# Query and key stacks in two float32r parts, two heads side by side in TensorE's rows

### What does this kernel compute?

```python
def _attention(x, W_q, W_k, W_v, W_o):
    q, k, v = split(x @ W_q.T), split(x @ W_k.T), split(x @ W_v.T)
    attn = softmax(0.25 * einsum('bnqd,bnkd->bnqk', q, k), axis=-1)
    o = einsum('bnqk,bnkd->bnqd', attn, v)
    return o.transpose(0, 2, 1, 3).reshape(b, l, dm) @ W_o.T
x = x + a_alpha * _attention(_ada_rmsnorm(x, ...), W_q, W_k, W_v, W_o)
x = x + f_alpha * _swiglu(_ada_rmsnorm(x, ...), gate_w, hidden_w, out_w, out_b)
...
```

### What was edited?

The stacks become float32r in two parts: 48 rows for each head, with 2 rows for the parts of the maxima (50 instead of 99). Two heads lie in one tile, the even one from row 0, the odd one from row 64, and the matmuls of such a pair go to different rows of TensorE and to neighbouring PSUM banks. One exponential and one reduction of maxima then work on two banks (1024 elements). The maxima of attention go through banks 0 and 1 alone, where they used 0 to 3, in 16 units over the first 10 steps; the lead uses 6 and 7 as before, as one pair. The split of q and k loses its middle part on ScalarE and one VectorE operation. The split of the maxima moves from VectorE to GpSimd, and the turning of the rows of groups 2 and 3 from steps 4 and 8 to steps 6 and 11. Not shown below are small moves of constants and of other banks.

```diff
-STACKED = ((0, 0, 1, 1, 0, 2), (0, 1, 0, 1, 2, 0))
+
+STACKED = ((0, 0, 1), (0, 1, 0))
 STACK = len(STACKED[0]) * HD
+HALF = P // 2
+PAIRS = HEADS // 2
+GP = G // 2
 LEAD = 8
+
+UNITS = (2, 2, 1, 2, 2, 1, 2, 2, 1, 1)
+ROWS_AT = {6: 2, 11: 3}
 SOFTMAX_SCALE = 0.25
...
     f["loads"](b)
     attn = f["attention"](b)
-    take(attn, LEAD)
+    take(attn, 10)
     nn = f["norm_next"](n) if more else idle(0)
     alternate(6, (attn, 1), (nn, 1))
     run(nn)
-    take(attn, HEADS - LEAD - 6)
-    qk0 = f["qk_next"](n, 0, (2, 3)) if more else idle(0)
+    qk0 = f["qk_next"](n, 0, (0, 1)) if more else idle(0)
     qk1 = f["qk_next"](n, 1, (6, 7)) if more else idle(0)
     nv = f["v_next"](n, (7, 6)) if more else idle(0)
-    lead = f["maxima_lead"](n, (6, 7)) if more else idle(0)
+    lead = f["maxima_lead"](n, (6,)) if more else idle(0)
     fin, hyp = f["attn_out"](b), f["hyper_slice"](b)
...
     f["out_bias"](b)
     take(ffn, 5)
-    alternate(4 * FC - 8, (ffn, 1), (lead, 1))
+    alternate(2 * FC - 4, (ffn, 1), (lead, 1), (ffn, 1))
     f["table"](ACT.Gelu)
...
     take(l1, 2)
     run(qk1)
-    alternate(2, (l1, 2), (lead, 2))
+    alternate(2, (l1, 2), (lead, 1))
     alternate(4, (l1, 2), (lead, 1))
...
             return nc.dram_tensor(name, shape, dt, kind="Internal").ap()

-        qk_dram = dram("qk_parts", (2, 3, D, T), BF16)
+        qk_dram = dram("qk_parts", (2, 2, D, T), F32)
         rows_dram = dram("rows", (B, NR * D), F32)
...
             Gh = sb("Gh", [P, KC, T], F32R, s)
             Gl = sb("Gl", [P, KC, T], F32R, s)
-            QT = sb("QT", [P, 2, 3, T], BF16, s)
-            QR = sb("QR", [P, T], F32, s)
+            QT = sb("QT", [P, 2, 2, T], F32R, s)
         with ExitStack() as s:
             ROWV = sb("ROWV", [P, 4 * D], F32, s)
+            ones = sb("ones", [P, P], F32, s)
         with ExitStack() as s:
...
             def rows_turned(b, g, k):

-                into = psum[0:3 * G, k, :].bitcast(BF16)[:, 0:T]
-                pe.wait_ge(*max_parts.at(b, (g, 3)))
+                pe.wait_ge(*max_parts.at(b, (g, 1)))
                 bank(k)
                 for t in range(TT):
-                    tr = pe.transpose(into[:, t * P:(t + 1) * P], NMp[:, t, :, :].rearrange("p q j -> p (q j)"), ident16[:, :])
+                    tr = pe.transpose(psum[0:2 * G, k, t * P:(t + 1) * P],
+                                      NMp[:, t, :, :, :].rearrange("p e q j -> p (e q j)").bitcast(F32), ident[:, :])
                 tr.then_inc(*max_turned.up(b, g))
                 free[k] = max_rows.at(b, g)

+            def maxima(b, pair, t, k):
+
+                bank(k)
+                bank(k + 1)
+                for e in range(2):
+                    rows = slice(HALF * e, HALF * e + STACK)
+                    pe.matmul(psum[:, k + e, :], QS[rows, pair, t * P:(t + 1) * P], KS[rows, pair, :], start=True, stop=True,
+                              tile_position=(HALF * e, 0)).then_inc(*max_summed.up(b, (pair, t, e)))
+                free[k] = free[k + 1] = max_reduced.at(b, (pair, t))
+
             def maxima_lead(n, banks):
-                for h in range(LEAD):
+                for pair in range(LEAD // 2):
                     for t in range(TT):
-                        i = h * TT + t
-                        k = banks[i % len(banks)]
-                        if t == 0 and h == 0:
-                            pe.wait_ge(*stacks_loaded[0].at(n))
-                        bank(k)
-                        pe.matmul(psum[:, k, :], QS[0:STACK, h, t * P:(t + 1) * P], KS[0:STACK, h, :], start=True,
-                                  stop=True).then_inc(*lead_summed.up(n, (h, t)))
-                        free[k] = lead_reduced.at(n, (h, t))
-                        if h >= G and h % G == 1 and t == 1:
-                            rows_turned(n, h // G - 1, banks[(i + 1) % len(banks)])
+                        if t == 0 and pair % (PAIRS // 2) == 0:
+                            pe.wait_ge(*stacks_loaded[pair // (PAIRS // 2)].at(n))
+                        k = banks[(pair * TT + t) % len(banks)]
+                        maxima(n, pair, t, k)
+                        if pair and pair % GP == 0 and t == 2:
+                            rows_turned(n, pair // GP - 1, k)
                         yield
...
             def attention(b):

-                def scores(step, j):
+                def scores(step, i):
                     g, kc = divmod(step, G)
-                    h, k = G * g + j, ring()
-                    if kc == 0 and j == 0:
-                        pe.wait_ge(*stacks_loaded[h // 8].at(b))
+                    pair, k = GP * g + i, 4 + 2 * i
+                    if kc == 0 and i == 0:
+                        pe.wait_ge(*stacks_loaded[g // 2].at(b))
                         pe.wait_ge(*max_stored.at(b, g))
                     bank(k)
-                    pe.matmul(psum[:, k, :], KS[0:STACK + 3, h, kc * P:(kc + 1) * P], QS[0:STACK + 3, h, :], start=True,
-                              stop=True).then_inc(*scored.up(b, (step, j)))
-                    free[k] = exped.at(b, (step, j))
-
-                def maxima(step, i):
-                    h, k = step + LEAD, 2 * i
-                    if step == 0 and i == 0:
-                        pe.wait_ge(*stacks_loaded[1].at(b))
-                    for q in range(2):
-                        t = 2 * i + q
-                        bank(k + q)
-                        mm = pe.matmul(psum[:, k + q, :], QS[0:STACK, h, t * P:(t + 1) * P], KS[0:STACK, h, :],
-                                       start=True, stop=True)
-                    mm.then_inc(*max_summed.up(b, (step, i)))
-                    free[k] = free[k + 1] = max_reduced.at(b, (step, i))
+                    bank(k + 1)
+                    for e in range(2):
+                        rows = slice(HALF * e, HALF * e + STACK + 2)
+                        pe.matmul(psum[:, k + e, :], KS[rows, pair, kc * P:(kc + 1) * P], QS[rows, pair, :], start=True,
+                                  stop=True, tile_position=(HALF * e, 0)).then_inc(*scored.up(b, (step, 2 * i + e)))
+                    free[k] = free[k + 1] = exped.at(b, (step, i))

                 def products(step):
                     g, kc = divmod(step, G)
                     if step == 0:
                         pe.wait_ge(*v_made.at(b, 1))
                     if kc == 0:
-                        bank(7)
-                    pe.wait_ge(*exped.at(b, (step, G - 1)))
+                        bank(3)
+                    pe.wait_ge(*exped.at(b, (step, GP - 1)))
                     for j in range(G):
-                        mm = pe.matmul(psum[32 * j:32 * j + 32, 7, :], VA[:, kc, G * g + j, :], PR[:, kc % 2, j, :],
+                        mm = pe.matmul(psum[32 * j:32 * j + 32, 3, :], VA[:, kc, G * g + j, :], PR[:, kc % 2, j, :],
                                        start=kc == 0, stop=kc == TT - 1, tile_position=(0, 32 * j))
                     mm.then_inc(*mixed.up(b, step))
                     if kc == TT - 1:
-                        free[7] = oa_first.at(b) if g == 0 else oa_made.at(b, g)
+                        free[3] = oa_first.at(b) if g == 0 else oa_made.at(b, g)
...
                     free[k] = on_made.at(b, g)

+                later = iter(units[LEAD // 2 * TT:])
                 for step in steps:
                     g, kc = divmod(step, G)
+                    count = UNITS[step] if step < len(UNITS) else 0
+                    if step == 0:
+                        pe.wait_ge(*stacks_loaded[1].at(b))
+                        if b == 0:
+                            pe.wait_ge(*ones_stored.at(0))
                     scores(step, 0)
+                    if count:
+                        maxima(b, *next(later), 0)
                     scores(step, 1)
-                    if step + LEAD < HEADS:
-                        maxima(step, 0)
-                    scores(step, 2)
-                    if kc == 1 and g:
-                        group_turned(g - 1, 2 if step < LEAD + 2 else 0)
                     if step:
                         products(step - 1)
-                    scores(step, 3)
-                    if step in (4, 8):
-                        rows_turned(b, step // 4 + 1, ring())
-                    if step + LEAD < HEADS:
-                        maxima(step, 1)
+                    if kc == 1 and g:
+                        group_turned(g - 1, 2)
+                    if step in ROWS_AT:
+                        rows_turned(b, ROWS_AT[step], 2)
+                    if count > 1:
+                        maxima(b, *next(later), 0)
                     yield
...
                     act.wait_ge(*qk_summed.at(n, (half, wq)))
                     act.activation(QT[:, wq, 0, :], psum[:, banks[wq], :], ACT.Copy).then_inc(*qt_high.up(n, (half, wq)))
-                    act.wait_ge(*qt_rest.at(n, (half, wq)))
```

(215 more changed lines are left out.)

48 lines of the change are left out of this document (21 added, 27 removed).

### What does the profiler show before the change?

The page is one execution under the profiler, slowest core; times in us unless marked ns, Lnnn a source line. Parts: engine busy times, 40 slices in busy tenths (PEclk is TensorE's granted clock), DMA queues, the critical chain, the costliest instruction groups (busy, mean ns, idle before and its releaser), DMA issues.

```text
span 1399.1 us, 17953 instructions
## 1 busy us (share of the span) xinstructions
PE 1159.2 (83%) x6538; PEld 732.0 (52%) x6538; DVE 944.6 (68%) x1824; ACT 678.1 (48%) x1129; POOL 149.2 (11%) x169
## 2 busy tenths in 40 slices
PE   5359898989898988988898989899889888885652
PEld 4113765367634864476537763576347642763442
DVE  6685676757775677577665767577757764454797
ACT  1347336742576247734673367534762467234320
POOL 1500100010001000010001000100001000101355
PEclk9679999999999999999999999999999999997765
DMA  3940413140422242042304132314203330013411
GB/s 79 274 104 1 86 54 76 48 85 18 85 75 46 41 102 75 1 86 68 105 6 86 35 70 73 60 26 102 75 18 69 84 78 1 18 34 100 128 59 62
DMA packets 73576, 94.18 MB, mean 67 GB/s; under 512 B 8424, under 2 KB 64392, under 8 KB 73232
## 3 DMA queue, kind: packets, MB, share of 16 engines
q1 hardware_dynamic: 71728, 85.69, 25.4%
q0 software_dynamic: 1760, 7.34, 1.7%
HBM read 69.51 MB, written 23.10 MB: 66 GB/s over the span
## 4 chain that ended last, share of the span: by engine, by line
PE 60%; DVE 22%; ACT 11%; issue 4%; DMA 2%; POOL 0%; SPq 0%; POOLq 0%; ACTq 0%; DVEq 0%
PE psum L724 9%; PE psum L627 9%; PE psum L603 8%; PE psum L701 6%; PE psum L779 5%; PE psum L732 4%; PE psum L614 4%; PE psum L584 3%; PE psum L785 2%; ACT PR L973 2%; PE psum L509 2%; PE psum L764 2%; PE psum L542 2%; DVE y L1479 2%; DVE NM L1259 2%
## 5 line engine op out<-in xcount | busy, mean ns | idle before, releaser
L973 ACT ACTIVATE PR<-psum 128x512 f32<-128x512 f32 x512 | 273.0, 598 | 89.0 <-PE psum L603 81.7
L1259 DVE TENSOR_REDUCE NM<-psum 128x1 f32<-128x512 f32 x256 | 169.3, 684 | 42.8 <-PE psum L584 42.8
L603 PE MATMUL psum<-QS,KS 99*128 99x512 bf16 x512 | 171.2, 393 | 17.9 <-ACT PR L973 10.3
L1275 DVE TENSOR_REDUCE NM<-psum 128x2 f32<-128x1024 f32 x128 | 151.8, 1222 | 38.7 <-PE psum L614 38.2
L603 PEld LDWEIGHTS psum<-QS,KS 99*128 99x128 bf16 x512 | 47.2, 99 | 185.9 <-ACT PR L973 133.8
L627 PE MATMUL psum<-PR,VA 128*32 128x512 f32 x1024 | 136.4, 605 | 0.7 <-ACT PR L973 0.7
L1524 POOL TENSOR_SCALAR rms<-ss 128x2 f32<-128x2 f32 x48 | 12.8, 267 | 1102.3 <-DVE ss L1153 1101.7
L584 PE MATMUL psum<-KS,QS 96*128 96x512 bf16 x256 | 100.3, 411 | 32.9 <-DMA KS<-qk_parts 17.3
L1008 ACT ACTIVATE SG<-psum 128x512 f32<-128x512 f32 x64 | 38.3, 598 | 166.1 <-PE psum L732 166.1
L779 PE MATMUL psum<-WUP_high,Hh 128*128 128x512 f32 x256 | 110.7, 432 | 0.0
L779 PE MATMUL psum<-WUP_low,Hh 128*128 128x512 f32 x256 | 102.1, 399 | 0.0
(11 more groups left out here) (199 smaller groups left out, 2545.8 us busy)
## 6 DMA issues: line engine op xcount, KB each, us to landing
HW<-in_hyper SPq DMA_DIRECT2D x32, 512.0 KB, 3.8
qk_parts<-QT SPq DMA_DIRECT2D x32, 384.0 KB, 5.0
QS<-qk_parts SPq DMA_DIRECT2D x96, 128.0 KB, 4.2
KS<-qk_parts SPq DMA_DIRECT2D x96, 128.0 KB, 4.0
XA<-in_x SPq DMA_DIRECT2D x8, 512.0 KB, 4.9
X<-in_x SPq DMA_DIRECT2D x8, 512.0 KB, 3.9
mid<-X SPq DMA_DIRECT2D x8, 512.0 KB, 2.7
x<-mid SPq DMA_DIRECT2D x8, 512.0 KB, 4.4
```

Source lines behind the costliest of these rows:

```text
L603: pe.matmul(psum[:, k, :], KS[0:STACK + 3, h, kc * P:(kc + 1) * P], QS[0:STACK + 3, h, :], start=True, stop=True).then_inc(*scored.up(b, ( ...
L973: act.activation(PR[:, step % 2, j, :], psum[:, ring(), :], ACT.Exp, scale=SOFTMAX_SCALE).then_inc(*exped.up(b, (step, j)))
L1259: dve.tensor_reduce(NM[:, h // G, t:t + 1, h % G], psum[:, banks[(h * TT + t) % len(banks)], :], AX.X, ALU.max, negate=True).then_inc(*lea ...
L1275: dve.tensor_reduce(NM[:, h // G, 2 * i:2 * i + 2, h % G], psum[:, 2 * i:2 * i + 2, :], AX.X, ALU.max, negate=True).then_inc(*max_reduced. ...
```

### How fast was the old version?

| what | value |
|---|---|
| measured, 3 runs | median 1399.46 us (1399.31 to 1405.43) |
| profiled execution | 1400.91 us, span 1399.1 us, mean granted clock 0.928 |
| busy share of the span | TensorE 83%, VectorE 68%, ScalarE 48%, GpSimd 11% |
| chain that ended last | TensorE 60%, VectorE 22%, ScalarE 11%, issue 4%, DMA 2% |
| first score matmul on the chain, two batches | 541 and 690.04 us, the second until about 738.5 us |
| q and k split after attention, on the chain | from 742.31 us: VectorE QR 0.69, ScalarE QT 0.64, VectorE QT 0.71 us |
| SwiGLU, 760 to 790 us | TensorE busy 10.00 of 10 us, granted clock 1.00 |
| TensorE busy of 10 us, from 720, 730, 740, 750 us | 9.62, 8.68, 7.68, 8.24 |
| granted clock in the same stretches | 1.00, 1.00, 0.98, 0.68 |

### Faster or slower?

The kernel now needs 7.8% more time.

The changed kernel takes 1509.65 us (median of 4 runs, 1504.96 to 1515.57) beside 1400.16 us for the kernel before (4 runs as well, 1399.31 to 1405.43): a ratio of 1.0776, with a 95% interval of 1.0726 to 1.0825. It is 110 us slower. The profiled execution took 1512.00 us.

What follows compares the result with a forecast made beforehand. TensorE nearly full in attention's first eight steps, ScalarE bounding the last; attention about even, q and k split about 3 us, paired lead 1 to 3, together 5 to 6 us a batch, some 45 in all: 1355 us, range 1305 to 1415.

Steps and rivals of the forecast that it cites:

- The first ten steps don't gain: Attention: 16 maxima units share one pair of banks, about 1.8 us each, 29 to 30 us where it took 28.
- strongest way to a slower kernel: TensorE idles more in attention, the granted clock falls, half clock gives about 1450 us; slower in all had chance 0.19.
- The rows of the last group: Attention: turned at step 11, needed at step 12, they add a wait for ScalarE's copy and a store, about 3 us.
- ScalarE sets the last steps: End of attention: two exponentials of 1024 elements bound each step at 2.15 us, 1.5 us less over six steps.
- about even: Attention in sum: a loss of about 3 us a batch, less the shorter loop and the VectorE work that leaves.
- the shorter loop: Last steps of attention: 2.15 us a step where the chain repeated every 2.40, 1.5 us less over six steps.
- a saving in VectorE's work: Attention: VectorE work that leaves was to offset part of the loss of about 3 us a batch; no size given.
- Sixteen paired lead matmuls for 32 in a full TensorE: Outside attention: 16 paired lead matmuls replace 32 where TensorE is full, giving 1 to 3 us a batch.
- the two weight loads of a pair: TensorE: float32r loads of 189 ns each, two of a pair lasting about as long as two plain matmuls.
- The split of q and k saves about 3 us on the chain: Outside attention: two operations of 0.6 to 0.7 us drop in each of four turns, about 3 us.

### Why was the prediction wrong?

Forecast was 1355 us, a gain of 45; measured were 1509.65, a loss of 110. The main cause: the change made TensorE's attention work shorter but put waits in its place, and TensorE ran a good part of it at half clock, so that attention became 11.4 us a batch longer (mean of six batches: 5.8 us in the first ten of its 16 steps, 5.6 in the rest). With three edits against these waits and the clock (a bank released after its own reduction, the rows of the last group one step earlier, TensorE kept busy ahead of attention) the kernel took 1435.32 us: 74 of the 110 us came back. The rest lies mostly in SwiGLU, 2.9 us a batch, where each pair of row matmuls costs 0.63 us of a full TensorE and one new wait stands, and in the last steps of attention, 2.4 us.

1. *The first ten steps don't gain, since 16 units share one pair of banks: about 1.8 us a unit, 29 to 30 us for 28.* The mechanism was right and the size nearly: units follow each other 1.91 us apart at full clock, and in the one batch that ran at full clock throughout (with 17 more matmuls of the whole array ahead of attention) the ten steps took 32.7 us for 30.8 before. So about 2 of the 5.8 us are these waits. That the shared pair is a price by itself was shown in the kernel before: with its maxima through one pair of banks alone it took 1477.1 us for 1402.7. The Trainium skill's page "TensorEngine Tiling (Array Packing)", section "PSUM Bottleneck", says that tiling makes TensorE faster but not the emptying of PSUM; this trace agrees, with a reduction of 1.22 us in each 1.91 us.

2. *The clock was named only as the strongest way to a slower kernel, with 1450 us, and stood in no term of the sum.* This is the step that failed most. The first ten steps ran at a mean clock of 0.81, about 14 us of 36.8 at half (1.2 GHz for 2.4); before, it was 0.97 of 30.8 us. Among the batches of the changed kernel, those with 8.5 us at half took 34.9 us and those with 18.5 took 38.4: 0.35 us for each, so by that rate about 4 of the 5.8 us, an estimate. Two things brought the clock down. The first was there before: TensorE waits for ScalarE at the end of the GELU layer, 1.9 and 1.2 us at a time (2.0 and 0.9 before), and the clock falls there in both kernels; but half clock lasted about 2 us into the attention of before, and 8 to 15 us into the new one. With 17 more matmuls of the whole array in those waits no batch but the first began attention at half clock, and the kernel took 1492.81 us. The second is new: even then the clock fell within the ten steps in six of the other seven batches, where TensorE never paused for more than 1.2 us, for a reduction. With each bank also released after its own reduction (pauses of at most 0.55 us) and the rows a step earlier, it fell there in two of seven. With the banks alone released the half clock from the end of the GELU layer stayed, and only 9 us came back, which fits that the three edits together gave more than their sum. The Trainium skill's page "TensorE: Matmul & The Clock Gate", section "A second HAM failure mode: psum-queue depth-cycling", tells of a kernel that cycles through PSUM banks, whose TensorE is idle so briefly and so often between groups of matmuls that its clock goes up and down; the falls within the ten steps agree, with 8.6 us of waits for reductions in such a batch, none over 1.2.

3. *The rows of the last group, turned at step 11 and needed at step 12, add a wait of about 3 us.* Right: 3.31 us. What it left out is the half clock behind the wait, 3.4 us in most batches. Moved to step 10, the kernel took 1482.67 us, 27 us less, which is more than the wait itself gave up (1.86 us a batch), since in six of eight batches no half clock followed it.

4. *ScalarE sets the last steps at 2.15 us each, 1.5 us less over six steps.* Wrong for the stretch. With the rows turned one step earlier, and no half clock, the rest of attention still took 18.27 us for 16.65 before, although TensorE was busy in it for less (14.99 us for 15.62). It waited 1.4 us for the rows and 1.5 us for VectorE, whose norm and split of the next batch's input are on the chain there: the q and k matmuls that need them stand ahead of the last products in TensorE's list. Before, it waited 1.3 us there in all, for exponentials. The sum went by score matmuls and exponentials alone and left out what else stands in the lists. It also came to "about even" for attention only by taking the shorter loop off once more, after a loss of about 3 us that had it in already, and by a saving in VectorE's work that had no price and that no run shows.

5. *Sixteen paired lead matmuls for 32 in a full TensorE give 1 to 3 us.* The wrong sign: SwiGLU became 2.7 us longer. A pair cost 0.63 us between other matmuls, where two matmuls of before cost 0.46 (twice 0.23); twelve of the 16 pairs stand in SwiGLU, which makes 2.0 us. Issuing each pair twice added only 0.23 us for the second, so the pair itself is as short as hoped, and 0.40 us is spent on the way from the whole array to the row pair and back. The Trainium skill's page "TensorEngine Tiling (Array Packing)", section "Key Properties", says that changing the tiling mode drains TensorE; the trace agrees, since the weight load of the matmul behind a pair starts at 666.95 us, just ahead of the pair's modelled end at 667.03, where in the kernel before the load behind a single matmul started with it, at 620.49 us. The forecast had priced the two weight loads of a pair, of 0.19 us each, one after the other; they ran together, in 0.21. The other 0.7 us of SwiGLU's loss are a wait that the forecast had no term for: with the lead on one pair of banks, the transposes of the maxima wait 1.4 us for the reduction just ahead of them, where the longest wait of SwiGLU before was 0.7.

6. *The split of q and k saves about 3 us on the chain.* Half right: the way from attention to SwiGLU became 1.5 us shorter. The GELU stretch, where the other half lies, became 1.7 us longer, and even a batch with about as little half clock in it as before took 43.85 us for 43.5, so that no saving shows there.

What stays open: why half clock lasts so much longer in the new attention than in the old one once the clock has fallen. It held for 43 us of a stretch in which TensorE was shown busy for 49.1 of 53.8 us (heads not side by side), and through 10 us in which it was shown busy for all 10 (more matmuls of 48 rows). The change of the parts from bfloat16 to float32r was not tried alone. Not tried either was a change of the order that puts the pairs of the lead together, to pay the switch less often, or a second pair of banks for the maxima.

### What carries over to other kernels?

When an engine that was full gets shorter work, look up what it waits for next, and put a price on the idle time itself: here a wait of 3.3 us was followed by 3.4 us at half clock, and the clock also fell in the midst of waits for one pair of banks that were never longer than 1.2 us. Count the whole lists of all engines in a stretch before saying which one will set it. And a pair of small matmuls is cheap among its own kind (0.23 us) but not between matmuls of the whole array (0.63 us): that speaks for putting such pairs together, which no run here has tried.

### What was not expected of the hardware?

The two matmuls of a pair run side by side: each takes 0.50 us from start to modelled end (the median of 512), the two together take 0.50, and a second pair right behind a first added only 0.23 us. Their weight loads overlap in the same way, 0.18 us each and 0.21 for both. The view of the changed kernel's maxima line (min/median/max in ns) and its timeline:

```profile
L578 PEld LDWEIGHTS psum<-KS,QS x512: 182/183/335, 49.9 to 1273.5; 48*128 48x128 f32 x171
L578 PE MATMUL psum<-KS,QS x512: 388/498/795, 49.9 to 1273.9; 48*128 48x512 f32 x171
```

```profile
589.40 0.21 PEld L578 LDWEIGHTS psum<-KS,QS 48*128 48x128 f32 x2 [1.10 <-DVE NM L1219]
589.43 0.50 PE L578 MATMUL psum<-KS,QS 48*128 48x512 f32 x2 [0.22 <-DVE NM L1219]
```

Unexpected too is how long half clock can last. In the kernel whose heads were not side by side it held for 41 us on end, and in the 35.7 us of these that lie in attention TensorE is shown busy for 32.9:

```profile
633.28:668.97 35.69, 32.91 (x90) 15.49 (x91) 12.70 (x12) 12.78 (x13) 0.42 (x2) 0.50 0.20 70
```
